# A recurrent step's VectorE work in another order, and one copy less

## The chip, the cores and the metric

One Trainium2 chip, one core. The metric is the device time of one launch in microseconds. In a unit of the loop below TensorE multiplies, ScalarE takes tanh and exp, VectorE does all the rest of the arithmetic; each engine works through its own queue in order, and they meet at semaphores.

## The reference, cut to what matters

The model is a stack of eight sublayers over x, two sequences of 512 tokens by 128 features. The change is in the first, a recurrent decoder with attention over 77 context rows. For each sequence, step by step over its 512 tokens:

```python
def step(h, x_t):
    score = tanh(concat(h, enc) @ W_att) @ V_att      # 77 scores
    attn = softmax(score)
    context = einsum("bs,bsh->bh", attn, enc)
    gz, gr, gh = split(concat(x_t, context) @ Wi + b, 3)
    rz, rr, rh = split(h @ Uh, 3)
    z, r = sigmoid(gz + rz), sigmoid(gr + rr)
    hh = tanh(gh + r * rh)
    return z * h + (1 - z) * hh
```

The seven sublayers behind it (experts, transformer layers, a quantized net, slots, and so on) are not touched.

## The kernel before, in words

`model` builds one stage after another; a stage is a block in which each engine has its own list of instructions, and all engines meet at its end. `recurrence` (L199) has two stages.

The first one (from L232) prepares: TensorE multiplies all tokens by the input weights, ScalarE writes the three products with their bias into the tile `gx` (L256; partition by token, gate and sequence) and the context's products into `encw` (L259), and VectorE makes `uh_h`, half of the candidate's recurrent weights (L247).

The second one (from L261) is the recurrence. A unit is one token of one sequence; units alternate between the two sequences, b = 0 and b = 1, so there are 1024 of them, and unit n needs the state that unit n - 2 wrote. All 128 partitions hold the features of one state. A unit goes like this:

- TensorE: the attention's part of h (L313), the recurrent products for the candidate (L315, halved weights) and for r (L316), the scores (L319), the product for z (L320), the context's part for the unit after next (L305), and a matmul over zeros that nothing reads (L331; in units 64 to 99 a piece of later work instead). The state is broadcast over 128 columns, so a product stands 128 times, in the columns 0 to 127 (z), 128 to 255 (r) and 256 to 383 (candidate) of a PSUM bank (`rec_ps`).
- ScalarE: tanh of the attention (L339) for unit n; then the gates' tanh (L343) and the candidate's tanh (L347) for unit n - 1; then exp for unit n, once for its values (L352) and once for their total, which is read out of the accumulator (L353). Sigmoid is written as a tanh of the half, so L347 computes tanh(gate_t * rh + pre), with the candidate's recurrent product `rh` as its scale.
- VectorE, in this order: weigh r and weigh z (L367: products of exp and `encw`, whose sum is read out of the accumulator into `sums`), the reciprocal of the total (L386), the addition of the recurrent products and `gx` (L377, into `rec`), the copy of the candidate's product out of PSUM (L388, into `rh`), the gates' pre-activation (L392), the candidate's weighted sum and pre-activation in one (L362), two products with z (L397, L399), half of the next unit's state (L372), and the new state (L416), which raises `h_ready` for TensorE.

An instruction that reads what another one of the same engine has just written also waits for a semaphore. Where more than one wait is written ahead of an instruction, the waits and their order matter here: L389 to L391 (sums, inv, rec) ahead of L392; L344 to L346 (pre_h, gates_done, rh_done) ahead of L347; L413 to L415 (hh, zc, zh) ahead of L416; in another stage, `step` and then `exps` (L487) ahead of L488.

Of the kernel before, what the change touches and what calls it, by code (L numbers as in the profile page):

```python
# [16 lines left out]
P = 128  # L17
# [47 lines left out]
@contextmanager  # L65
def stage(nc, names):


    ctx = ExitStack()
    sems = namedtuple("Semaphores", names)(*[ctx.enter_context(nc.semaphore(nc.get_next_instruction_name() + n))  # L70
                                             for n in names.split()])
    with nc.Block() as block:  # L72
        yield block, sems
    release()
    for sem in sems:
        nc.gpsimd.sem_clear(sem)
    HELD.append(ctx)
# [6 lines left out]
def sbuf(ctx, nc, name, shape, dt=F32):  # L84
    return ctx.enter_context(nc.sbuf_tensor(nc.get_next_instruction_name() + name, shape, dt))
# [113 lines left out]
def recurrence(nc, k, small, nT, hist, f, mask8, own_dram, rows_dram, small_dram):  # L199
# [8 lines left out]
    wi_x, wi_c, uh = g_("wi_x"), g_("wi_c"), g_("uh")  # L208
    with ExitStack() as ctx:
        zeros = sbuf(ctx, nc, "zeros", [P, T], BF16)  # L210
        gx = sbuf(ctx, nc, "gx", [P, T, 3, B])
        encw = sbuf(ctx, nc, "encw", [P, 3, B, S])
        uh_h = sbuf(ctx, nc, "uh_h", [P, P])
        tanh_s = sbuf(ctx, nc, "tanh_s", [P, B, S])
        expo = sbuf(ctx, nc, "expo", [P, B, S])
        junk = sbuf(ctx, nc, "junk", [P, 8, S])
        v2 = {n: sbuf(ctx, nc, n, [P, B]) for n in "total inv rh hh half zc zh".split()}
        total, inv, rh, hh, half, zc, zh = v2.values()
        rec, pre = (sbuf(ctx, nc, n, [P, B, 3]) for n in ("rec", "pre"))
        sums = sbuf(ctx, nc, "sums", [P, B, 2])  # L220
        again = sbuf(ctx, nc, "again", [P, B, S])
        gate_t = sbuf(ctx, nc, "gate_t", [P, B, 2])
        rec_ps = [k.ps[:, 4 + b, :] for b in range(B)]
        att, sco = ([k.ps[:, n + b, :] for b in range(B)] for n in (0, 2))
        Z, R, H = 0, 1, 2
        wide = P

        mods = [sbuf(ctx, nc, f"mods{l}", [P, 774]) for l in range(NL)]
        maskrow = sbuf(ctx, nc, "maskrow", [1, B * (T + S)], BF16)
# [2 lines left out]
        with stage(nc, "made kept halved bias") as (block, s):  # L232
            @block.tensor
            def _(e):
                for g in range(3):
                    for b in range(B):
                        e.matmul(k.ps[:, 2 * g + b, :], wi_x[:, g * P:(g + 1) * P], nT[:, b * T:(b + 1) * T],
                                 start=True, stop=True).then_inc(s.made, 1)
                for g in range(3):
                    mm = e.matmul(k.ps[:, 6, g * B * S:(g + 1) * B * S], wi_c[:, g * P:(g + 1) * P], encT,  # L240
                                  start=(g == 0), stop=True, skip_group_check=True)
                mm.then_inc(s.made, 1)

            @block.vector
            def _(e):
                e.memset(zeros[:], 0.0).then_inc(s.halved, 1)
                e.tensor_scalar(uh_h[:], uh[:, H * P:(H + 1) * P], 0.5, None, ALU.mult).then_inc(s.halved, 1)  # L247
                e.tensor_scalar(maskrow[:], mask8, -1e30, None, ALU.mult).then_inc(s.bias, 1)

            @block.scalar  # L250
            def _(e):
                e.activation(f.identb[:], k.ident, ACT.Copy).then_inc(s.kept, 1)
                for g in range(3):
                    for b in range(B):
                        e.wait_ge(s.made, 2 * g + b + 1)
                        e.activation(gx[:, 0:T, g, b], k.ps[:, 2 * g + b, :], ACT.Identity,  # L256
                                     bias=g_("gru_b")[:, g:g + 1]).then_inc(s.kept, 1)
                e.wait_ge(s.made, 7)
                e.activation(encw[:].rearrange("p g b s -> p (g b s)"), k.ps[:, 6, 0:3 * B * S], ACT.Copy).then_inc(s.kept, 1)  # L259

        with stage(nc, "h_ready att_ps tanh_done scores exp_done total_done u_ps inv_done sums rec rh_done half_done "  # L261
                       "pre_gates pre_h gates_done hh_done zc_done zh_done mods own sent filled zeroed ones modded mod raised") as (block, s):
            units = [(t, b) for t in range(T) for b in range(B)]
            NU = len(units)
# [68 lines left out]
            @block.scalar  # L333
            def _(e):
                for n in range(NU + 1):
                    if n < NU:
                        t, b = units[n]
                        e.wait_ge(s.att_ps, n + 1)
                        e.activation(tanh_s[:, b, :], att[b][:, 0:S], ACT.Tanh).then_inc(s.tanh_done, 1)  # L339
                    if n:  # L340
                        t, b = units[n - 1]
                        e.wait_ge(s.pre_gates, n)
                        e.activation(gate_t[:, b, :], pre[:, b, Z:H], ACT.Tanh, scale=0.5).then_inc(s.gates_done, 1)  # L343
                        e.wait_ge(s.pre_h, n)  # L344
                        e.wait_ge(s.gates_done, n)
                        e.wait_ge(s.rh_done, n)  # L346
                        e.activation(hh[:, b:b + 1], gate_t[:, b, R:R + 1], ACT.Tanh, scale=rh[:, b:b + 1],  # L347
                                     bias=pre[:, b, H:H + 1]).then_inc(s.hh_done, 1)
                    if n < NU:
                        t, b = units[n]  # L350
                        e.wait_ge(s.scores, n + 1)
                        e.activation(expo[:, b, :], sco[b][:, 0:S], ACT.Exp).then_inc(s.exp_done, 1)  # L352
                        e.activation(again[:, b, :], sco[b][:, 0:S], ACT.Exp,  # L353
                                     accum_out=total[:, b:b + 1]).then_inc(s.total_done, 1)

            @block.vector
            def _(e):
# [16 lines left out]
                def recurrent_part(n):  # L374
                    t, b = units[n]
                    e.wait_ge(s.u_ps, n + 1)
                    e.tensor_tensor(rec[:, b, :], rec_ps[b][:, 0:3 * wide:wide], gx[:, t, :, b], ALU.add).then_inc(s.rec, 1)  # L377

                e.wait_ge(s.h_ready, 1)
                halve(0)  # L380
                for n, (t, b) in enumerate(units):
                    e.wait_ge(s.exp_done, n + 1)
                    weigh(R, b)
                    weigh(Z, b)
                    e.wait_ge(s.total_done, n + 1)
                    e.reciprocal(inv[:, b:b + 1], total[:, b:b + 1]).then_inc(s.inv_done, 1)  # L386
                    recurrent_part(n)
                    e.tensor_copy(rh[:, b:b + 1], rec_ps[b][:, H * wide:H * wide + 1]).then_inc(s.rh_done, 1)  # L388
                    e.wait_ge(s.sums, 2 * n + 2)  # L389
                    e.wait_ge(s.inv_done, n + 1)  # L390
                    e.wait_ge(s.rec, n + 1)  # L391
                    e.scalar_tensor_tensor(pre[:, b, Z:H], sums[:, b, Z:H], inv[:, b:b + 1], rec[:, b, Z:H], ALU.mult,  # L392
                                           ALU.add).then_inc(s.pre_gates, 1)
                    gate(H, b).then_inc(s.pre_h, 1)
                    e.wait_ge(s.gates_done, n + 1)
                    e.wait_ge(s.half_done, n + 1)
                    e.scalar_tensor_tensor(zh[:, b:b + 1], gate_t[:, b, Z:Z + 1], 1.0, half[:, b:b + 1], ALU.add,  # L397
                                           ALU.mult).then_inc(s.zh_done, 1)
                    e.tensor_scalar(zc[:, b:b + 1], gate_t[:, b, Z:Z + 1], -0.5, 0.5, ALU.mult, ALU.add).then_inc(s.zc_done, 1)  # L399
                    if n + 1 < NU:  # L400
                        e.wait_ge(s.h_ready, n + 2)
                        halve(n + 1)
                    l = n - MOD_UNIT - 6 * NL
                    if 0 <= l < NL:
                        e.wait_ge(s.modded, 6 * NL)
                        e.tensor_tensor(f.mod[:, l].rearrange("p n c b -> p (n c) b"),
                                        k.ps[:, 6, 12 * l:12 * l + 12].rearrange("p (m b) -> p m b", b=B),
                                        mods[l][:, 768:774].unsqueeze(2).to_broadcast([P, 6, B]), ALU.add).then_inc(s.mod, 1)
                    elif l == NL:
                        scales = f.mod[:].rearrange("p l n c b -> p (l n) c b")[:, :, 0, :]  # L410
                        e.wait_ge(s.mod, NL)
                        e.tensor_scalar(scales, scales, 1.0, None, ALU.add).then_inc(s.raised, 1)
                    e.wait_ge(s.hh_done, n + 1)  # L413
                    e.wait_ge(s.zc_done, n + 1)
                    e.wait_ge(s.zh_done, n + 1)  # L415
                    e.scalar_tensor_tensor(hist[:, b:b + 1, t + 1], hh[:, b:b + 1], zc[:, b:b + 1], zh[:, b:b + 1],  # L416
                                           ALU.mult, ALU.add).then_inc(s.h_ready, 1)
# [2496 lines left out]
```

## Time and profile before

| what | value |
|---|---|
| time, median of 3 runs | 4511.85 us (4510.32 to 4512.98) |
| the profiled execution's own time | 4511.87 us |
| its span, first to last instruction | 4509.8 us |
| busy: TensorE matmul, VectorE, ScalarE, GpSimd | 3919.9, 3104.5, 2408.0, 432.2 us |
| granted TensorE clock over the span | 0.916 |
| units of the recurrence | 1024 |

Busy times are sums over the whole span, of stages with different limits. The record of an instruction begins when it starts on its engine and ends when its result is written; the next one on that engine may start before that. TensorE's ends are modelled. Semaphore instructions are not counted as busy; they have rows of their own (DVEq and ACTq are the queues of VectorE and ScalarE). Records are shown to 0.01 us.

### The profile page before, as it was taken

To read this page: it belongs to the slowest core of one execution; us is meant where nothing else is said; L and a number is where in the kernel's file an instruction comes from. 1 tells how busy PE (TensorE), PEld (TensorE's weight loads), DVE (VectorE), ACT (ScalarE), POOL (GpSimd) and SP (SyncE) were. 2 spreads that over 40 slices of the span, in tenths; PEclk is the share of its full clock that TensorE was granted. 3 is DMA by queue.
4 is the path that set the end of the run, shared out by engine and by line. 5 is a ranking of instruction groups with operands and counts; after the bars stand their busy time and mean duration, and the time that the engine had idled before them with its cause. 6 is when DMAs were issued, how large, how long until landed. Compare 5 with 4: busy or idle time off the path is not lost. (4 is left out here: it accounts for less than half of the span.)

```text
span 4509.8 us, 85158 instructions
## 1 busy us (share of the span) xinstructions
PE 3919.9 (87%) x24206; PEld 2615.8 (58%) x24561; DVE 3104.5 (69%) x17959; ACT 2408.0 (53%) x8507; POOL 432.2 (10%) x342
## 2 busy tenths in 40 slices
PE   8999999999999999888888888888887246979887
PEld 6988888888888888652333333333333124634456
DVE  6888888888888888657666666666664455456543
ACT  5666666666666666445565555555555222246332
POOL 4000000000000000001111110111111010034310
PEclk9999999999999999898888888888888567989998
DMA  1000000000000000013122112222220003400001
GB/s 60 2 2 2 2 2 2 2 2 2 2 2 2 2 2 2 14 37 69 46 51 47 40 44 44 55 51 55 51 53 17 9 0 86 135 25 6 13 8 43
DMA packets 92106, 122.09 MB, mean 27 GB/s; under 512 B 28292, under 2 KB 75583, under 8 KB 91396
## 3 DMA queue, kind: packets, MB, share of 16 engines
q1 hardware_dynamic: 91651, 116.82, 10.3%
q8 instruction: 190, 3.11, 0.3%
q14 instruction: 265, 2.16, 0.2%
HBM read 85.42 MB, written 30.53 MB: 26 GB/s over the span
## 5 line engine op out<-in xcount | busy, mean ns | idle before, releaser
L1337 DVE TENSOR_REDUCE I-45463nmax<-ps 128x1 f32<-128x512 f32 x768 | 500.6, 685 | 201.0 <-PE ps L1005 191.0
L1225 ACT ACTIVATE I-45466prob<-ps 128x512 f32<-128x512 f32 x768 | 428.6, 594 | 235.3 <-remote 117.3
L339 ACT ACTIVATE I-206tanh_s<-ps 128x77 f32<-128x77 f32 x1024 | 242.4, 237 | 467.5 <-PE ps L313 467.5
L313 PE MATMUL ps<-I-201hist,I-49small 128*128 128x77 f32 x2048 | 456.4, 304 | 35.0 <-DVE I-201hist L416 8.2
L319 PE MATMUL ps<-I-206tanh_s,I-49small 128*128 128x77 f32 x2048 | 454.7, 304 | 0.0
L313 PEld LDWEIGHTS ps<-I-201hist,I-49small 128*128 128x128 f32 x2048 | 304.6, 188 | 248.8 <-DVE I-201hist L416 247.5
L347 ACT ACTIVATE I-212hh<-I-220gate_t,I-217pre,I-211rh 128x1 f32<-128x1 f32 x1024 | 396.0, 387 | 89.6 <-DVE I-217pre L362 6.0
L320 PE MATMUL ps<-I-201hist,I-49small 128*128 128x128 f32 x2048 | 439.5, 296 | 0.0
L315 PE MATMUL ps<-I-201hist,I-205uh_h 128*128 128x128 f32 x2048 | 439.5, 296 | 0.0
L1005 PE MATMUL ps<-I-64kS,I-63qS 96*128 96x512 bf16 x768 | 346.9, 471 | 89.1 <-DVE I-45463nmax L1337 58.0
L367 DVE SCALAR_TENSOR_TENSOR I-208junk<-I-204encw,I-207expo 128x77 f32<-128x77 f32 x2048 | 401.7, 233 | 1.8 <-ACT I-207expo L352 1.6
L316 PE MATMUL ps<-I-201hist,I-49small 128*128 128x128 f32 x2048 | 393.9, 273 | 0.0
L362 DVE CUSTOM_DVE_ANT_0 I-208junk<-I-204encw,I-207expo,I-216rec 128x77 f32<-128x77 f32 x1024 | 362.0, 354 | 1.7 <-issue 1.7
L416 DVE SCALAR_TENSOR_TENSOR I-201hist<-I-212hh,I-214zc,I-215zh 128x1 f32<-128x1 f32 x1024 | 224.6, 219 | 191.9 <-ACT I-212hh L347 188.4
L305 PE MATMUL ps<-I-49small 128*128 128x77 f32 x2048 | 350.7, 253 | 1.4 <-PEq L72 1.4
L319 PEld LDWEIGHTS ps<-I-206tanh_s,I-49small 128*128 128x128 f32 x2048 | 304.6, 188 | 27.8
L305 PEld LDWEIGHTS ps<-I-49small 128*128 128x128 f32 x2048 | 310.7, 192 | 1.6 <-issue 1.6
L315 PEld LDWEIGHTS ps<-I-201hist,I-205uh_h 128*128 128x128 f32 x2048 | 311.0, 192 | 0.0
L320 PEld LDWEIGHTS ps<-I-201hist,I-49small 128*128 128x128 f32 x2048 | 311.0, 192 | 0.0
L316 PEld LDWEIGHTS ps<-I-201hist,I-49small 128*128 128x128 f32 x2048 | 310.8, 192 | 0.0
L392 DVE SCALAR_TENSOR_TENSOR I-217pre<-I-218sums,I-210inv,I-216rec 128x2 f32<-128x2 f32 x1024 | 227.2, 222 | 83.0 <-DVE I-216rec L377 3.4
L331 PE MATMUL ps<-I-202zeros 128*128 128x512 bf16 x741 | 280.8, 379 | 0.0
(557 smaller groups left out, 7731.5 us busy)
## 6 DMA issues: line engine op xcount, KB each, us to landing
I-63qS<-parts SPq DMA_DIRECT2D x96, 192.0 KB, 4.8
parts<-I-45475room SPq DMA_DIRECT2D x36, 384.0 KB, 2.6
parts<-I-45475room SPq DMA_DIRECT2D x36, 256.0 KB, 2.2
I-64kS<-parts SPq DMA_DIRECT2D x48, 192.0 KB, 4.9
I-65084spread<-gates_rows SPq DMA_DIRECT2D x24, 256.0 KB, 4.0
I-65085spread<-gates_rows SPq DMA_DIRECT2D x22, 256.0 KB, 4.1
I-65086spread<-gates_rows SPq DMA_DIRECT2D x22, 256.0 KB, 4.1
parts<-I-45475room SPq DMA_DIRECT2D x36, 128.0 KB, 1.8
```

Of the source, the lines that this page charges most:

```text
L305: e.matmul(att[b][:, 0:S], w_e, encT[:, b * S:(b + 1) * S], start=True, stop=False)
L313: e.matmul(att[b][:, 0:S], w_h, now.to_broadcast([P, S]), start=False, stop=True).then_inc(s.att_ps, 1)
L315: e.matmul(row[:, H * wide:(H + 1) * wide], uh_h[:], now, start=True, stop=True, skip_group_check=True)
L316: e.matmul(row[:, R * wide:(R + 1) * wide], uh[:, R * P:(R + 1) * P], now, start=True, stop=True, skip_group_check=True)
L319: e.matmul(sco[b][:, 0:S], v_rep, tanh_s[:, b, :], start=True, stop=True).then_inc(s.scores, 1)
L320: e.matmul(row[:, Z * wide:(Z + 1) * wide], uh[:, Z * P:(Z + 1) * P], now, start=True, stop=True, skip_group_check=True).then_inc(s.u_ps, 1)
L347: e.activation(hh[:, b:b + 1], gate_t[:, b, R:R + 1], ACT.Tanh, scale=rh[:, b:b + 1], bias=pre[:, b, H:H + 1]).then_inc(s.hh_done, 1)
L362: return e.tensor_tensor_reduce(junk[:, 2 * g + b, :], encw[:, g, b, :], expo[:, b, :], inv[:, b:b + 1], rec[:, b, g:g + 1], ALU.mult, ALU ...
L367: e.scalar_tensor_tensor(junk[:, 2 * g + b, :], encw[:, g, b, :], 1.0, expo[:, b, :], ALU.mult, ALU.mult, accum_out=sums[:, b, g:g + 1]).t ...
L1005: e.matmul(k.ps[:, b, :], qS[0:ROWS_QK, c, 4 * m + j, i * P:(i + 1) * P], kS[0:ROWS_QK, c, 4 * m + j, :], start=True, stop=True, skip_grou ...
L1225: e.activation(prob[:, tau % 2, j, :], k.ps[:, b, :], ACT.Exp, scale=scale).then_inc(free[b], 1)
L1337: e.tensor_reduce(nmax[:, U % HG, i, j:j + 1], k.ps[:, use[0], :], AX.X, ALU.max, negate=True).then_inc(free[use[0]], 1)
```

## The change

VectorE's order becomes weigh r, addition, reciprocal, weigh z, gates' pre-activation. `gx` gets a fourth column of zeros, and the addition takes four columns out of PSUM, at 100, 190, 280 and 370: one of z, one of r, two of the candidate's. The fourth sum is the candidate's recurrent product itself, plus zero, and L347 takes it as its scale; the copy and its semaphore go. The three waits ahead of the gates' pre-activation are written as inv, rec, sums.

```diff
-        gx = sbuf(ctx, nc, "gx", [P, T, 3, B])
+        gx = sbuf(ctx, nc, "gx", [P, T, 4, B])
...
-        v2 = {n: sbuf(ctx, nc, n, [P, B]) for n in "total inv rh hh half zc zh".split()}
-        total, inv, rh, hh, half, zc, zh = v2.values()
-        rec, pre = (sbuf(ctx, nc, n, [P, B, 3]) for n in ("rec", "pre"))
+        v2 = {n: sbuf(ctx, nc, n, [P, B]) for n in "total inv hh half zc zh".split()}
+        total, inv, hh, half, zc, zh = v2.values()
+        rec, pre = sbuf(ctx, nc, "rec", [P, B, 4]), sbuf(ctx, nc, "pre", [P, B, 3])
...
-        Z, R, H = 0, 1, 2
+        Z, R, H, AGAIN = 0, 1, 2, 3
         wide = P
+        first, apart = 100, 90
...
                 e.memset(zeros[:], 0.0).then_inc(s.halved, 1)
+                e.memset(gx[:, :, AGAIN, :], 0.0).then_inc(s.halved, 1)
...
                         e.wait_ge(s.pre_h, n)
                         e.wait_ge(s.gates_done, n)
-                        e.wait_ge(s.rh_done, n)
-                        e.activation(hh[:, b:b + 1], gate_t[:, b, R:R + 1], ACT.Tanh, scale=rh[:, b:b + 1],
+                        e.activation(hh[:, b:b + 1], gate_t[:, b, R:R + 1], ACT.Tanh, scale=rec[:, b, AGAIN:AGAIN + 1],
                                      bias=pre[:, b, H:H + 1]).then_inc(s.hh_done, 1)
...
                     e.wait_ge(s.u_ps, n + 1)
-                    e.tensor_tensor(rec[:, b, :], rec_ps[b][:, 0:3 * wide:wide], gx[:, t, :, b], ALU.add).then_inc(s.rec, 1)
+                    e.tensor_tensor(rec[:, b, :], rec_ps[b][:, first:first + 4 * apart:apart], gx[:, t, :, b], ALU.add).then_inc(s.rec, 1)
...
                     weigh(R, b)
-                    weigh(Z, b)
+                    recurrent_part(n)
                     e.wait_ge(s.total_done, n + 1)
                     e.reciprocal(inv[:, b:b + 1], total[:, b:b + 1]).then_inc(s.inv_done, 1)
-                    recurrent_part(n)
-                    e.tensor_copy(rh[:, b:b + 1], rec_ps[b][:, H * wide:H * wide + 1]).then_inc(s.rh_done, 1)
-                    e.wait_ge(s.sums, 2 * n + 2)
+                    weigh(Z, b)
                     e.wait_ge(s.inv_done, n + 1)
                     e.wait_ge(s.rec, n + 1)
+                    e.wait_ge(s.sums, 2 * n + 2)
                     e.scalar_tensor_tensor(pre[:, b, Z:H], sums[:, b, Z:H], inv[:, b:b + 1], rec[:, b, Z:H], ALU.mult,
                                            ALU.add).then_inc(s.pre_gates, 1)
```

## Rows read from the trace of the kernel before

**Rows 1.** Windows: us; busy PE, PEld, DVE, ACT, POOL; granted clock; DMA share, GB/s.
```profile
31.20:1858.20 1827.00, 1790.08 (x13074) 1548.17 (x13320) 1548.89 (x14329) 1189.54 (x6138) 40.31 (x19) 1.00 0.01 3
1858.20:4509.80 2651.60, 2115.99 (x11079) 1058.97 (x11187) 1548.19 (x3585) 1207.77 (x2352) 386.26 (x316) 0.86 0.17 42
```

**Rows 2.** Waits in the recurrence: who waited, for whom; us in total, times, longest.
```profile
PEld ps L313 <- DVE I-201hist L416: 247.5, 986, 0.6
DVE I-201hist L416 <- ACT I-212hh L347: 188.4, 992, 0.5
```

**Rows 3.** Timeline of one unit: start us, length us, engine, line, operation.
```profile
1001.52 0.20 ACT L353 ACTIVATION_READ_ACCUMULATOR I-219again<-ps 128x1 f32 x1
1001.55 0.23 DVE L367 SCALAR_TENSOR_TENSOR I-208junk<-I-204encw,I-207expo 128x77 f32<-128x77 f32 x1
...
1001.71 0.23 DVE L367 SCALAR_TENSOR_TENSOR I-208junk<-I-204encw,I-207expo 128x77 f32<-128x77 f32 x1
1001.87 0.08 DVE L367 DVE_READ_ACCUMULATOR I-208junk<-I-204encw,I-207expo 128x1 f32 x1
1001.87 0.16 DVE L386 RECIPROCAL I-210inv<-I-209total 128x1 f32<-128x1 f32 x1
...
1001.94 0.14 DVE L377 TENSOR_TENSOR I-216rec<-ps,I-203gx 128x3 f32<-128x3 f32 x1
...
1002.00 0.15 DVE L388 COPY I-211rh<-ps 128x1 f32<-128x1 f32 x1
...
1002.23 0.22 DVE L392 SCALAR_TENSOR_TENSOR I-217pre<-I-218sums,I-210inv,I-216rec 128x2 f32<-128x2 f32 x1
...
1002.46 0.44 PE L319 MATMUL ps<-I-206tanh_s,I-49small 128*128 128x77 f32 x2
1002.48 0.20 ACT L343 ACTIVATE I-220gate_t<-I-217pre 128x2 f32<-128x2 f32 x1
1002.64 0.08 DVE L362 DVE_READ_ACCUMULATOR2_ANT I-217pre<- 128x1 f32 x1
...
1002.74 0.43 PE L320 MATMUL ps<-I-201hist,I-49small 128*128 128x128 f32 x2
1002.77 0.39 ACT L347 ACTIVATE I-212hh<-I-220gate_t,I-217pre,I-211rh 128x1 f32<-128x1 f32 x1
...
1003.06 0.21 ACT L352 ACTIVATE I-207expo<-ps 128x77 f32<-128x77 f32 x1
...
1003.19 0.22 DVE L416 SCALAR_TENSOR_TENSOR I-201hist<-I-212hh,I-214zc,I-215zh 128x1 f32<-128x1 f32 x1 [0.19 <-ACT I-212hh L347]
...
1003.33 0.23 DVE L367 SCALAR_TENSOR_TENSOR I-208junk<-I-204encw,I-207expo 128x77 f32<-128x77 f32 x1
```

**Rows 4.** Lines in the recurrence: count, busy us, mean ns, idle us before, releaser.
```profile
L392 DVE SCALAR_TENSOR_TENSOR I-217pre<-I-218sums,I-210inv,I-216rec 128x2 f32<-128x2 f32 x1023 | 227.0, 222 | 82.9 <-DVE I-216rec L377 3.4
...
L388 DVE COPY I-211rh<-ps 128x1 f32<-128x1 f32 x1023 | 151.4, 148 | 0.0
```

**Rows 5.** Timeline of the first router.
```profile
1872.94 0.41 ACT L464 ACTIVATE I-44594lg<-I-44594lg 128x248 f32<-128x248 f32 x1 [5.47 <-DVE I-44594lg L486]
1873.46 0.41 DVE L488 TENSOR_REDUCE I-44601red<-I-44594lg 128x8 f32<-128x248 f32 x1 [0.55 <-ACT I-44594lg L464]
```

**Rows 6.** Source lines with semaphore instructions: ns min/median/max, first and last start.
```profile
L391 DVEq EVENT_SEMAPHORE  x1024: 49/50/50, 30.2 to 1856.8; - x171
...
L487 DVEq EVENT_SEMAPHORE  x2: 21/21/21, 1873.4 to 3760.8; - x2
...
L1224 ACTq EVENT_SEMAPHORE  x190: 17/17/17, 2063.4 to 3412.9; - x190
```

**Rows 7.** Timeline of the stage that prepares the recurrence.
```profile
18.85 0.75 DVE L248 TENSOR_SCALAR I-227maskrow<-I-61gates 1x1178 bf16<-1x1178 uint8 x1
...
26.74 0.63 ACT L259 ACTIVATE I-204encw<-ps 128x462 f32<-128x462 f32 x1
...
27.68 0.21 DVE L359 COPY I-201hist<-I-49small 128x1 f32<-128x1 f32 x2 [8.08 <-PEq L72]
```

More of the change, by code:

```diff
@@ L259, in _ @@
                 e.activation(encw[:].rearrange("p g b s -> p (g b s)"), k.ps[:, 6, 0:3 * B * S], ACT.Copy).then_inc(s.kept, 1)
-        with stage(nc, "h_ready att_ps tanh_done scores exp_done total_done u_ps inv_done sums rec rh_done half_done "
+        with stage(nc, "h_ready att_ps tanh_done scores exp_done total_done u_ps inv_done sums rec half_done "
                        "pre_gates pre_h gates_done hh_done zc_done zh_done mods own sent filled zeroed ones modded mod raised") as (block, s):
```

## The prediction, made before the changed kernel ran

> **What bounds the kernel now.** First the table by stretch: the recurrence, from 31.20 to 1858.20 us, takes 1827.00 us of the span of 4509.8 us, and TensorE's granted clock is 1.00 (2.4 GHz) all through it [rows 1]. No engine is full: TensorE is busy 1790.08 us of it, VectorE 1548.89 us, ScalarE 1189.54 us, and TensorE's share is no proof of a bound, since it runs a filler matmul in each unit. Then the waits of that stretch: VectorE's last instruction of a unit waits 188.4 us for the candidate (L347), and weight loads of L313 wait 247.5 us for VectorE's new state (L416) [rows 2]. So engines wait for each other in a ring. Then the timeline of one unit, which names the ring [rows 3]: weigh r (L367) starts at 1001.55, the gates' pre-activation (L392) at 1002.23, ScalarE's gate tanh (L343) at 1002.48, the candidate's tanh (L347) at 1002.77, the state (L416) at 1003.19, the next unit's weigh r at 1003.33. That is 1.78 us for one of 1024 units; 1024 x 1.78 = 1823 us, the stretch. The state is not the only way round: exp (L352) stands behind L347 in ScalarE's queue and starts at 1003.06, and the next weigh r, 0.14 after L416, starts 0.06 after exp's end (1003.06 + 0.21). Whatever delays L392 or L347 delays every following unit by the same amount.
>
> **How long a wait takes, by its place in the list.** The change rearranges waits, so this decides. Where the wait written first ends last, the instruction follows its producer at once: L416 (three waits, the candidate's first) starts at 1003.19, and L347 ended at 1002.77 + 0.39 = 1003.16: 0.03 us [rows 3]. Where the last of three written waits ends last, it doesn't: L392 waits for sums, inv, rec in this order; rec's addition (L377) ends at 1001.94 + 0.14 = 1002.08, and L392 starts at 1002.23: 0.15 us. The copy L388 that stands between them ends at 1002.15 and is inside this wait; the 82.9 us of idle time ahead of L392, 0.08 a unit, lies behind the copy [rows 4]. Where the middle one of three ends last: L347 waits for pre_h, gates_done, rh_done; L343 ends at 1002.68, L347 starts at 1002.77: 0.09 us; pre_h's producer, the accumulator read of L362, ends at 1002.72, and a first-written wait would let L347 go at 1002.75 [rows 3]. Where the second of two ends last: L488 waits for step, then exps; ScalarE's L464 ends at 1872.94 + 0.41 = 1873.35, L488 starts at 1873.46: 0.11 us [rows 5]. The program shows why: the first written wait rides on the instruction, the others go into a semaphore instruction ahead of it, which has its own length, 50 ns at L391 (two waits), 21 ns at L487 (one wait), 17 ns at L1224 (one wait, on ScalarE) [rows 6].
>
> **The change part by part.** (1) The order on VectorE. Start-to-start steps of [rows 3]: weigh to its read 0.16, reciprocal to the next 0.07 (1001.87 to 1001.94), addition to the next 0.06 (1001.94 to 1002.00). Before, from weigh r: weigh z 0.16, reciprocal 0.32, addition 0.39, its end 0.53, L392 0.68. After: addition 0.16, reciprocal 0.22, weigh z 0.29, its accumulator read 0.45, which ends 0.08 later at 0.53. The sums are now last, and the diff writes their wait last of three, behind inv and rec: 0.15 again, so L392 at 0.68. What gates L392 changes from the addition to the sum of z, and both end 0.53 after weigh r: 0.00 gained. Each of the six steps is good to 0.01; I take 0.00, between -0.01 and +0.02.
>
> (2) The moved instructions' own waits. The addition waits for TensorE's L320, which ends at 1002.74 + 0.43 = 1003.17, while the addition would now stand at 1003.33 + 0.16 = 1003.49: cover of 0.3 us. The reciprocal waits for the total; ScalarE's accumulator read (L353) ends at 1001.52 + 0.20 = 1001.72, 0.17 after weigh r, and 0.03 more makes 0.20, against its slot at 0.22: cover of 0.02 us. If that is gone, reciprocal, weigh z and L392 all slip by what is missing. Queued behind the reciprocal are weigh z, L392, L362 and the rest of the unit.
>
> (3) The copy L388, 151 us busy in all at 0.15 each, goes. It lies inside the wait for the addition, so nothing comes back: 0.00. A fourth column of the addition adds two elements' worth of reading per partition (one of PSUM, one of gx); by three columns in 0.14 us I take 0.00 to 0.01 us, and it is no longer last before L392.
>
> (4) L347 loses its third wait. What ends last for it is gates_done, now the second of two: the case of L488, 0.11 us, not of three with the middle one last, 0.09. One wait alone has its semaphore instruction run after the wake, 17 ns on ScalarE. Bounds: 0.00 (the end stays at 0.09) and +0.03 (0.11 plus rounding, on VectorE); nearest by engine is the 17 ns, and I take +0.015. Below nothing it cannot fall by much: with pre_h first the start is 1002.75 at the earliest, -0.02.
>
> (5) Around the loop. The memset of gx's fourth column (1024 elements) joins VectorE's three instructions, of which the last ends at 18.85 + 0.75 = 19.60, while ScalarE ends this stage at 26.74 + 0.63 = 27.37 and VectorE then idles 8.08 us [rows 7]: hidden by some 7 us. ScalarE's six writes into gx go from a step of six words to one of eight: each element stands alone already, so 0, at most a microsecond or two once. One semaphore less to clear: under 0.1 us.
>
> Sum: 1024 x (0.00 + 0.015) = +15 us on the profiled execution's own 4511.87 us (span 4509.8 us and 2.1 us around it), which is the median of the runs shown (4511.85) to 0.02 us: **4527 us**. By the bounds of (1) and (4), -0.01 to +0.05 a unit: 4502 to 4563; with both near their middle 4512 to 4545.
>
> **The rivals.** (a) The candidate is not delayed: one wait less costs nothing, or pre_h sets L347. For it: pre_h's end is only 0.04 before gates' end plus wake; against: 0.11 at L488. Time: 4512, no change. (b) The last-written wait is cheap after all, because VectorE's own accumulator read is seen at once: L392 at 0.53 + 0.03 = 0.56, -0.12 a unit, 4527 - 123 = 4404. Against it stands L392 now, whose last wait also is for VectorE itself and takes 0.15. The ring through TensorE would nearly hold this: exp could start 0.12 earlier than it does, by L319's end (1002.46 + 0.44) plus 0.04. (c) The semaphore instruction checks the sums second, not first: L392 0.09 after the sums, as L347 behind the gates, -0.06 a unit: 4527 - 61 = 4466. It decides if the waits in that instruction are checked in the order in which they are written; that L392 now waits long for the one written last, with inv long there, speaks for the other order. (d) Instructions count, not waits: the copy's step of 0.06 comes off the ring, 4512 - 61 = 4451; it decides if L392 has to queue behind the copy. Against it the idle 0.08 us behind the copy. (e) The cover of 0.02 in (2) is gone, or the addition, reading PSUM right behind the accumulator read, starts only when that has ended (0.08 later): +0.05 on L392, 4527 + 51 = 4578; nothing in [rows 3] has the addition in that place, but the reciprocal stands there now and loses nothing.
>
> The Trainium skill, page "VectorE: DVE Perf Modes", section "Rules for kernel authors", says of chained VectorE operations to minimize their count and not the semaphores; section "The DRAIN you can't avoid" adds that a semaphore after each operation cost nothing extra there. By that rule this change, one operation less in a unit, is rival (d). Here the trace speaks against it: a wait costs 0.03 us at L416 and 0.15 us at L392, by where it is written.
>
> **How the numbers follow.** Forecast 0.66, (a) 0.14, (b) 0.05, (c) 0.05, (d) 0.03, (e) 0.07. A measurement of this kernel tells 0.2%, 9 us, from no change. Faster: (b), (c), (d): 0.13. Same: (a) and the forecast's lower part (under +0.009 a unit), 0.14 + 0.14 = 0.28. Slower: the rest of the forecast and (e), 0.59. The range of 8 in 10 holds the forecast's range and (a), and a little to either side: 4495 to 4550; outside stay (b), (c), (d) and (e), 0.20.
>
> **What would show it.** In the changed kernel's timeline: the addition 0.16 behind weigh r, the reciprocal at 0.22, weigh z at 0.29 (step 1, 2); L392 0.15 behind the end of z's accumulator read and 0.68 behind weigh r (step 1); the candidate's tanh 0.10 to 0.11 behind the gates' end, instead of 0.09 (step 4); no idle time ahead of the reciprocal; a unit of 1.79 to 1.80 us. I am wrong if L392 follows the accumulator read by under 0.1 us (b, c), if the unit is shorter by the copy's 0.06 (d), or if the reciprocal is late (e).

## The result, and the profile after

The changed kernel takes 4532.7 us (median of 5 runs), the kernel before 4512.5 us beside it: a ratio of 1.0045, 95% interval 1.0034 to 1.0056. It is slower, by 20.2 us, where 15 were forecast. The profiled execution took 4532.53 us (span 4530.5 us).

The table by stretch, to be held against [rows 1]: the recurrence, and what follows it.

```profile
31.20:1877.90 1846.70, 1803.04 (x13077) 1548.59 (x13323) 1474.88 (x13309) 1189.84 (x6138) 40.70 (x19) 1.00 0.01 3
1877.90:4530.50 2652.60, 2117.81 (x11079) 1058.84 (x11187) 1548.78 (x3586) 1207.75 (x2352) 386.48 (x316) 0.86 0.17 42
```

The recurrence now takes 1846.7 us instead of 1827.0; what follows takes 2652.6 instead of 2651.6. So the 20 us lie in the recurrence.

The timeline of one unit of the changed kernel (start us, length us, engine, line), which answers to [rows 3]; the second row is the end of the unit before it.

```profile
1012.16 0.20 ACT L354 ACTIVATION_READ_ACCUMULATOR I-218again<-ps 128x1 f32 x1
1012.25 0.22 DVE L416 SCALAR_TENSOR_TENSOR I-201hist<-I-211hh,I-213zc,I-214zh 128x1 f32<-128x1 f32 x1 [0.39 <-ACT I-211hh L348]
1012.39 0.23 DVE L368 SCALAR_TENSOR_TENSOR I-208junk<-I-204encw,I-207expo 128x77 f32<-128x77 f32 x1
...
1012.55 0.08 DVE L368 DVE_READ_ACCUMULATOR I-208junk<-I-204encw,I-207expo 128x1 f32 x1
1012.55 0.16 DVE L378 TENSOR_TENSOR I-215rec<-ps,I-203gx 128x4 f32<-128x4 f32 x1
1012.62 0.15 DVE L387 RECIPROCAL I-210inv<-I-209total 128x1 f32<-128x1 f32 x1
1012.69 0.22 DVE L368 SCALAR_TENSOR_TENSOR I-208junk<-I-204encw,I-207expo 128x77 f32<-128x77 f32 x1
...
1012.83 0.09 DVE L368 DVE_READ_ACCUMULATOR I-208junk<-I-204encw,I-207expo 128x1 f32 x1
...
1013.06 0.22 DVE L392 SCALAR_TENSOR_TENSOR I-216pre<-I-217sums,I-210inv,I-215rec 128x2 f32<-128x2 f32 x1
...
1013.32 0.20 ACT L345 ACTIVATE I-219gate_t<-I-216pre 128x2 f32<-128x2 f32 x1
1013.48 0.08 DVE L363 DVE_READ_ACCUMULATOR2_ANT I-216pre<- 128x1 f32 x1
...
1013.62 0.39 ACT L348 ACTIVATE I-211hh<-I-219gate_t,I-216pre,I-215rec 128x1 f32<-128x1 f32 x1
...
1014.04 0.22 DVE L416 SCALAR_TENSOR_TENSOR I-201hist<-I-211hh,I-213zc,I-214zh 128x1 f32<-128x1 f32 x1 [0.20 <-ACT I-211hh L348]
...
1014.17 0.23 DVE L368 SCALAR_TENSOR_TENSOR I-208junk<-I-204encw,I-207expo 128x77 f32<-128x77 f32 x1
```

Read it from weigh r at 1012.39. The addition (L378) stands at 0.16, the reciprocal at 0.23, weigh z at 0.30, its accumulator read (L368 at 1012.83) at 0.44, which ends at 0.53, and L392 at 0.67: 0.14 behind that end. Before it was 0.68. The gates' tanh (L345) ends at 1013.52 and the candidate's tanh (L348) starts at 1013.62: 0.10 us, before 0.09. Up to the next weigh r at 1014.17 the unit takes 1.78 us. These rows show almost nothing of 20 us.

The rest stands in the second row. That L416, at 1012.25, sat idle for 0.39 us, while the one at 1014.04 sat idle for 0.20. Both wait for the candidate; in the usual unit L416 follows the candidate's end by 0.03 (1013.62 + 0.39 = 1014.01 to 1014.04), and before the one at 1012.25 the candidate had ended at about 1012.03, 0.2 us earlier. Such a unit comes every eighth time. The waits of the recurrence (us in total, times, longest), to be held against [rows 2]:

```profile
PEld ps L315 <- DVE I-201hist L416: 266.9, 986, 0.5
DVE I-201hist L416 <- ACT I-211hh L348: 223.9, 1017, 0.5
```

TensorE's wait for the state is longer by 19.4 us, about the whole change. VectorE's wait for the candidate is longer by 35.5 us, which is no measure of it: VectorE is also busy for 74 us less (1474.88 instead of 1548.89), and so waits more.

To put numbers on it, all 1023 distances between two starts of exp were taken from each trace: their median is the usual unit, and a unit more than 0.04 us above it is called late; what it has in excess is its late time. In the changed kernel the median is 1.781 us (before 1.775), and 114 units are late at L416, by 22.3 us together. In the kernel before 40 units are late on VectorE, 8 at each of five places, by 8.2 us together. Both have 8 units late by 0.28 us at the candidate's tanh on ScalarE. The account: 1024 x 0.006 = 6 us from the usual unit, and 22.3 - 8.2 = 14 us from the late ones: 20 us.

The late units of the kernel before were in its trace, as waits that end in nothing visible (two rows of VectorE's waits in the recurrence, not shown so far):

```profile
DVE I-217pre L392 <- DVE I-216rec L377: 3.4, 8, 0.4
DVE I-208junk L362 <- issue: 1.7, 8, 0.2
```

Eight times each, 0.2 to 0.4 us a time. L392 is late there behind an addition that ended on time. That these are the same kind of late unit is settled below.

### The profile page after: what moved, and what is told of

It is laid out like the page before. It is cut to its first block and busy times, and to the rows that moved or that the text cites. A ratio compares the mean times of both kernels' runs of the same rounds, so it can differ in the third digit from the quotient of the medians.

```text
span 4530.5 us, 84134 instructions
## 1 busy us (share of the span) xinstructions
PE 3934.2 (87%) x24206; PEld 2615.7 (58%) x24561; DVE 3031.7 (67%) x16936; ACT 2408.0 (53%) x8507; POOL 432.4 (10%) x342
## 5 line engine op out<-in xcount | busy, mean ns | idle before, releaser
L1337 DVE TENSOR_REDUCE I-43413nmax<-ps 128x1 f32<-128x512 f32 x768 | 500.8, 686 | 201.4 <-PE ps L1005 191.5
L1225 ACT ACTIVATE I-43416prob<-ps 128x512 f32<-128x512 f32 x768 | 428.6, 594 | 235.4 <-remote 117.4
L368 DVE SCALAR_TENSOR_TENSOR I-208junk<-I-204encw,I-207expo 128x77 f32<-128x77 f32 x2048 | 463.1, 226 | 1.6 <-ACT I-207expo L353 1.6
L315 PEld LDWEIGHTS ps<-I-201hist,I-49small 128*128 128x128 f32 x2048 | 304.6, 188 | 268.4 <-DVE I-201hist L416 266.9
L348 ACT ACTIVATE I-211hh<-I-219gate_t,I-216pre,I-215rec 128x1 f32<-128x1 f32 x1024 | 395.7, 386 | 97.9 <-DVE I-216pre L363 3.0
L416 DVE SCALAR_TENSOR_TENSOR I-201hist<-I-211hh,I-213zc,I-214zh 128x1 f32<-128x1 f32 x1024 | 225.1, 220 | 224.8 <-ACT I-211hh L348 223.9
L363 DVE CUSTOM_DVE_ANT_0 I-208junk<-I-204encw,I-207expo,I-215rec 128x77 f32<-128x77 f32 x1024 | 362.4, 354 | 0.0
L392 DVE SCALAR_TENSOR_TENSOR I-216pre<-I-217sums,I-210inv,I-215rec 128x2 f32<-128x2 f32 x1024 | 226.7, 221 | 147.2 <-DVE I-208junk L368 0.2
```

Source lines behind the costliest of these rows:

```text
L315: e.matmul(att[b][:, 0:S], w_h, now.to_broadcast([P, S]), start=False, stop=True).then_inc(s.att_ps, 1)
L363: return e.tensor_tensor_reduce(junk[:, 2 * g + b, :], encw[:, g, b, :], expo[:, b, :], inv[:, b:b + 1], rec[:, b, g:g + 1], ALU.mult, ALU ...
L368: e.scalar_tensor_tensor(junk[:, 2 * g + b, :], encw[:, g, b, :], 1.0, expo[:, b, :], ALU.mult, ALU.mult, accum_out=sums[:, b, g:g + 1]).t ...
L1225: e.activation(prob[:, tau % 2, j, :], k.ps[:, b, :], ACT.Exp, scale=scale).then_inc(free[b], 1)
L1337: e.tensor_reduce(nmax[:, U % HG, i, j:j + 1], k.ps[:, use[0], :], AX.X, ALU.max, negate=True).then_inc(free[use[0]], 1)
```

## The experiments

All are edits of the changed kernel. "Usual unit" and "late" are worked out as above; late is VectorE's part. The kernel before ran again beside each group of runs: its row has the lowest and the highest of the three medians.

| kernel | time, us | ratio to before (95%) | usual unit, us | late units, us in all |
|---|---|---|---|---|
| before | 4512.5 to 4513.6 | 1 | 1.775 | 40, 8.2 |
| changed | 4532.7 | 1.0045 (1.0034 to 1.0056) | 1.781 | 114, 22.3 |
| sums first | 4421.9 | 0.9798 (0.9783 to 0.9813) | 1.673 | 114, 22.2 |
| nine memsets | 4511.4 | 0.9994 (0.9985 to 1.0003) | 1.781 | 0 |
| eight memsets | 4553.7 | 1.0094 (1.0077 to 1.0111) | 1.781 | 114, 39.6 |
| third wait | 4522.7 | 1.0018 (1.0009 to 1.0027) | 1.770 | 114, 23.7 |
| copy only | 4539.8 | 1.0056 (1.0041 to 1.0072) | 1.787 | 114, 22.3 |
| sums first, third wait, nine memsets | 4394.2 | 0.9740 (0.9724 to 0.9757) | 1.664 | 0 |

**The place of a wait in the list: sums first.**

```diff
                     weigh(Z, b)
+                    e.wait_ge(s.sums, 2 * n + 2)
                     e.wait_ge(s.inv_done, n + 1)
                     e.wait_ge(s.rec, n + 1)
-                    e.wait_ge(s.sums, 2 * n + 2)
```

> The changed kernel with one edit: the three waits ahead of the gates' pre-activation are written as sums, inv, rec. Theory (a wait's price goes by its place in the list): the pre-activation follows z's accumulator read by 0.03 us instead of 0.14, about 0.11 us less in each of 1024 units: near 4423 us (4415 to 4440), median unit 1.67 us. Rival (VectorE's own results reach it late, wherever the wait is written): the gap stays 0.14 us and the time 4533 us.

It took 4421.9 us, 2% less than the kernel before; its operations and their order are those of the changed kernel, and the three waits alone are written in another order. Its timeline (z's accumulator read, L392, the gates' tanh):

```profile
1011.43 0.08 DVE L368 DVE_READ_ACCUMULATOR I-208junk<-I-204encw,I-207expo 128x1 f32 x1
1011.55 0.22 DVE L392 SCALAR_TENSOR_TENSOR I-216pre<-I-217sums,I-210inv,I-215rec 128x2 f32<-128x2 f32 x1
...
1011.80 0.20 ACT L345 ACTIVATE I-219gate_t<-I-216pre 128x2 f32<-128x2 f32 x1
```

The read ends at 1011.51 and L392 starts at 1011.55: 0.04 us instead of 0.14. The usual unit falls by 0.108 us. That VectorE's own results reach it late, wherever the wait is written, is out: the price goes by the place in the list. The late units are as in the changed kernel, 114 at L416.

**One wait more ahead of the candidate's tanh.**

```diff
                         e.wait_ge(s.gates_done, n)
+                        e.wait_ge(s.rec, n)
                         e.activation(hh[:, b:b + 1], gate_t[:, b, R:R + 1], ACT.Tanh, scale=rec[:, b, AGAIN:AGAIN + 1],
```

> The changed kernel with a third wait, on rec, which has long been satisfied, written last ahead of the candidate's tanh. Theory (with one wait in it the semaphore instruction has all its length behind the wake, with two it has passed the first before): the gap from the gates' end to the candidate's tanh falls from 0.094 to 0.083 us, median unit 1.770 us, 11 us less: 4521 us. Rival (a wait more costs time, or none): 4533 us or some microseconds above, the gap 0.094 us or longer.

It took 4522.7 us, 10 us less than the changed kernel, with one wait more. Its timeline (the gates' tanh, the candidate's tanh):

```profile
1010.41 0.20 ACT L345 ACTIVATE I-219gate_t<-I-216pre 128x2 f32<-128x2 f32 x1
...
1010.70 0.39 ACT L349 ACTIVATE I-211hh<-I-219gate_t,I-216pre,I-215rec 128x1 f32<-128x1 f32 x1
```

From 1010.61 to 1010.70 it is 0.09 again. The median gap over all units is 0.083 us (before 0.083, changed 0.093), and the usual unit goes from 1.781 to 1.770 us. So dropping the copy's wait had made the candidate later. The rows of the semaphore instruction ahead of it (ns min/median/max), in the kernel before, in the changed kernel and in this one:

```profile
L346 ACTq EVENT_SEMAPHORE  x1024: 232/234/236, 30.6 to 1857.2; - x171
...
L347 ACTq EVENT_SEMAPHORE  x1024: 17/17/17, 31.2 to 1877.4; - x171
...
L348 ACTq EVENT_SEMAPHORE  x1024: 232/234/236, 31.4 to 1868.1; - x171
```

With one wait in it the semaphore instruction begins 0.030 us behind the end of the gates' tanh and ends at 0.047 (medians): all its 17 ns come after the wake. With two it begins 0.198 us ahead of that end and is over 0.036 us behind it. Its two waits are the two written last, as the first written one rides on the tanh. So the wait that it looks at first was passed long before the gates were done: it is the one written last (rh_done before, rec here), and the one for the gates comes after it.

**The copy alone.**

```diff
                     weigh(R, b)
-                    recurrent_part(n)
+                    weigh(Z, b)
                     e.wait_ge(s.total_done, n + 1)
                     e.reciprocal(inv[:, b:b + 1], total[:, b:b + 1]).then_inc(s.inv_done, 1)
-                    weigh(Z, b)
+                    recurrent_part(n)
+                    e.wait_ge(s.sums, 2 * n + 2)
                     e.wait_ge(s.inv_done, n + 1)
                     e.wait_ge(s.rec, n + 1)
-                    e.wait_ge(s.sums, 2 * n + 2)
```

> The changed kernel with VectorE's old order and old order of waits: only the fourth column and the dropped copy are left of the change. Theory (the copy lay inside the wait for the addition): the pre-activation stays 0.14 us behind the addition's end and 0.68 behind weigh r, the candidate is 0.01 us later; median unit 1.786 us. In whole time 4514 us if VectorE's blocks of 128 instructions end where it is hidden, up to 4540 if they end where it isn't. Rival (the copy's own step of 0.06 us comes off): median unit 1.72 us, 4452 us.

It took 4539.8 us, more than the changed kernel and 26 us more than the kernel before beside it: 12 us from the usual unit and 14 us from late units, of which it has as many as the changed kernel. Its timeline (the addition, L392, the gates' tanh, the candidate's tanh):

```profile
1010.75 0.14 DVE L378 TENSOR_TENSOR I-215rec<-ps,I-203gx 128x4 f32<-128x4 f32 x1
...
1011.04 0.22 DVE L392 SCALAR_TENSOR_TENSOR I-216pre<-I-217sums,I-210inv,I-215rec 128x2 f32<-128x2 f32 x1
...
1011.30 0.20 ACT L345 ACTIVATE I-219gate_t<-I-216pre 128x2 f32<-128x2 f32 x1
...
1011.59 0.39 ACT L348 ACTIVATE I-211hh<-I-219gate_t,I-216pre,I-215rec 128x1 f32<-128x1 f32 x1
```

The addition ends at 1010.89 and L392 starts at 1011.04: 0.15, as with the copy between them [rows 3]. The copy was inside the wait, and taking it away gave nothing back. The usual unit is 1.787 us, 0.012 above before: 0.010 at the candidate and 0.002 at the addition, whose record is 3 ns longer with four columns. Against this kernel the new order alone is worth 0.006 us a unit, 6 us in all.

**The late units: nine memsets, and eight.**

```diff
+        spare = sbuf(ctx, nc, "spare", [P, 16])
...
                     elif l == NL:
...
                         e.tensor_scalar(scales, scales, 1.0, None, ALU.add).then_inc(s.raised, 1)
+                        for i in range(9):
+                            e.memset(spare[:, i:i + 1], 0.0)
```

The memsets are run once, in unit 106, and nothing reads what they write. The theory comes from counting. In the trace a unit of the changed kernel has 16 VectorE instructions (accumulator reads and semaphore instructions are instructions too), before it had 17. Late units come every 8 units: 128 instructions. Queue 14 of the page, the one for instructions (packets, MB), before and after:

```profile
q14 instruction: 265, 2.16, 0.2%
```

```profile
q14 instruction: 256, 2.10, 0.2%
```

In the trace 264 of the first and 256 of the second are of 8192 bytes, eight fewer; the ninth is one of 176 bytes that starts 0.09 us behind the start of the span before and 0.05 us ahead of it after. At 128 instructions to a packet, 1024 instructions less make 1024 / 128 = 8. Among these packets, which are of all engines, one series comes every 14.4 us (8 units) after and every 13.4 us (7.5 units) before. VectorE's own records say the same: counted in order of time, every one of the 114 late starts after, and of the 40 before, stands at the same place of 128. ScalarE, with 7 instructions a unit, has its eight late ones 128 units, or 7 times 128 instructions, apart.

With 17 instructions a unit, a block of 128 ends at another place of the unit each time and passes through all 17; five of these show (L392, L362, its accumulator read, L416, and weigh r). With 16 it ends at the same place every time. In the first hundred units that is L391's semaphore instruction, and no unit is late; units 100 to 106 add one instruction each (L406 and L412), after them it is L416, and every eighth unit is.

> The changed kernel with nine VectorE memsets of one column added once, in unit 106, so that the count of VectorE instructions ahead of the later units is a whole number of units (7 + 9 = 16) more than in the first hundred. Theory (the 114 late states, 0.195 us each in every eighth unit, are the place where VectorE's instruction stream passes from one block of 128 instructions to the next): the late states vanish as they are absent in the first hundred units, 22 us less: near 4511 us, with the median unit unchanged at 1.78 us. Rival (something else comes every 8 units, such as a transfer or the new order itself): 4533 us.

It took 4511.4 us, 21 us less than the changed kernel, by nine instructions more. The wait of the state for the candidate in its recurrence is back near that of before:

```profile
DVE I-201hist L419 <- ACT I-211hh L349: 202.0, 1017, 0.5
```

223.9 - 202.0 = 22 us, and no unit is late on VectorE. Its usual unit is still 1.781 us, so 6 us of the change remain, and the 8 us of late units of the kernel before are gone as well. The kernel with eight has the same diff with `range(8)`.

> As the run with nine added memsets, with eight: one instruction fewer, once, so the ends of VectorE's blocks of 128 instructions move by one instruction. Seven more than in the first hundred units put them ahead of the state L416, sixteen ahead of the semaphore instruction of L391, where nothing shows; fifteen put them ahead of the gates' pre-activation, which the kernel before shows 0.345 us late in such units. Theory (the place in the unit decides): 114 units with the pre-activation 0.345 us late, 39 us more than with nine: 4550 us, median unit 1.78 us. Rival (the nine memsets freed the loop by something else than their number, so eight do as well): 4511 us.

It took 4553.7 us: one memset of one column less, once in the launch, costs 42 us, of which the late units have 39.6. Its timeline shows a late unit (z's accumulator read, L393, which is the gates' pre-activation here):

```profile
1005.13 0.08 DVE L369 DVE_READ_ACCUMULATOR I-208junk<-I-204encw,I-207expo 128x1 f32 x1
...
1005.70 0.22 DVE L393 SCALAR_TENSOR_TENSOR I-217pre<-I-218sums,I-210inv,I-216rec 128x2 f32<-128x2 f32 x1 [0.49 <-DVE I-208junk L369]
```

The read ends at 1005.21, and L393 starts 0.49 us behind it, instead of 0.14. The waits of the recurrence have it in one row, the 114 late ones and a short one:

```profile
DVE I-217pre L393 <- DVE I-208junk L369: 56.2, 115, 0.5
```

So the number of instructions decides, and with it the place in the unit at which a block ends. Of the places that show, L392 and L416 come right behind a semaphore instruction (L391, L415), L362 and its accumulator read come first and second behind L392, and weigh r comes right behind the state. A likely reason is that VectorE's queue had just been held there, so that nothing was waiting in it that would cover the gap; that is argued from the places and was not tested, the places themselves are shown.

The Trainium skill, page "Runtime: NRT & Kernel Launch", section "Instruction fetch mechanics", says that engines refill their instruction memory in blocks of 16 KiB, 256 instructions, and that crossing a block is mostly hidden. Here VectorE's blocks are of 128 instructions by the distance of the late units, and a crossing costs between 0 and 0.35 us by the place at which it falls; the measurement decides.

**All three at once.**

> The changed kernel with the three edits at once: sums written first, a third wait on rec ahead of the candidate's tanh, nine memsets in unit 106. Theory (they add): 110, 11 and 21 us less than the changed kernel's 4533: near 4390 us, median unit 1.66 us, no late states. Rival (the scores' ring through TensorE, 0.02 us from its bound with sums first, stops it): 1.67 us and 4400 us.

It took 4394.2 us, 2.6% less than the kernel before and 3.1% less than the changed one. The gains of the single runs (111, 10 and 21 us) would give 4391. The waits of its recurrence, and its stretch:

```profile
DVE I-201hist L420 <- ACT I-211hh L350: 191.1, 1017, 0.5
...
PEld ps L316 <- DVE I-201hist L420: 4.9, 17, 0.4
```

```profile
31.50:1735.20 1703.70, 1688.90 (x13078) 1546.08 (x13324) 1475.63 (x13306) 1163.62 (x6135) 40.77 (x19) 1.00 0.01 3
```

TensorE's wait for the state, 266.9 us in the changed kernel, is 4.9 us: TensorE is busy 1688.9 of 1703.7 us, and the usual unit, 1.664 us, is 0.002 above what the gains add up to. That a ring through TensorE bounds the unit next is likely, but not shown: its busy time counts the filler matmul (L331 in the kernel before), and no run leaves that out.

## Why the prediction was right in size, and where it was not

- **Step 1, the new order.** Right: L392 0.67 behind weigh r (0.68 forecast), 0.14 behind the end of the accumulator read (0.15). It rests on two errors that cancel: the addition takes 0.07 to the next instruction and not 0.06, and weigh z behind the reciprocal reaches its read in 0.145 and not 0.16. Over all units L392 comes 0.005 us earlier.
- **Step 2, the covers.** Held. The reciprocal stands at 0.23 behind weigh r; in the usual unit the total ends 0.17 behind it, and 0.03 more makes 0.20.
- **Step 3, the copy.** Right, by the run with the copy alone: 0.15 us from the addition's end to L392 with and without the copy, and 0.002 us for the fourth column.
- **Step 4, the candidate.** Right in sign and mechanism, mis-sized: 0.010 us and not 0.015. By the run with a third wait it is the list of waits that does it, and of the 17 ns of the semaphore instruction some 10 show, as with two waits a part of it still comes behind the wake.
- **Step 5, the preparing stage.** Right: it ends 0.4 us later, and most of that is there at its start.
- **The sum.** Here a step failed: it took one usual unit 1024 times. By the steps above, the change costs 6 us, and within 0.2% that is "same". The other 14 us come from late units, for which the sum had no term (the run with nine memsets takes them away): the change takes one instruction of 17, and with 16 VectorE's blocks end at the same place of the unit each time. That 15 was near 20 is luck. The row was there: [rows 1] has 1827.0 us for the stretch, and 1024 units of 1.775 us are 1818; 9 us were left over, and I rounded the unit to 1.78 and asked no further.
- **The rivals.** (b) and (c) are out by L392's 0.14 us; (b) is what the sums written first would have brought. (d) is out by the run with the copy alone, whose unit is no shorter. (a) is out by the candidate's gap, 0.093 us instead of 0.083, (e) by the reciprocal on time.

## What to carry to other kernels

Where an instruction waits for several semaphores, write the wait that ends last first: here this one line is worth 2.4% of the kernel. A change that removes a wait or a copy takes nothing off while the same gap waits for something else, and it can make the rest dearer. In a loop written out in full, count VectorE's instructions per turn: with 17 the gap at the end of a block of 128 wandered through the turn, with 16, which divides 128, it stayed at one place, for better (nine memsets) or worse (eight). So compare the usual turn and the whole loop separately before crediting a difference of 1% to the edit.

## What the runs showed of the hardware that was not expected

- One VectorE instruction more or less, once, moves the whole kernel by 42 us (4511.4 with nine, 4553.7 with eight).
- One wait more, long satisfied, makes the instruction behind it 0.010 us earlier (gap 0.083 instead of 0.093 us).
- A gap at the end of an instruction block is 0.345 us at the gates' pre-activation, 0.29 at the candidate's weighted sum, 0.2 at the state, 0.11 at weigh r, 0.06 at the accumulator read of L362, and 0 at the semaphore instruction of L391.
